# First attention in blocks of four heads and two batches, with half of the output product, the norms and the key products inside it

## The diff under test

Stage A now takes a block of four heads and two batches where it took a pair of heads and four batches; the blocks run in such an order that the first two batches are complete after five blocks. Block 6 (counted from 0) holds the output product of the first four token tiles, blocks 6 and 7 their layer norm and RMS norm and the transposes of the weights and of the normed tokens; the key and value products of these tiles stand between the last units. The output product of the other tiles follows the last unit, between the first query products of stage B; their norms stand between the quantisation of the first keys and the query rotations, their transposes and key products between the first units of stage B. The bias is loaded for four heads at a time, six times in all (twice the bytes of a load of before, which there were eight of). Query weights are read from the whole matrix instead of from a slice loaded for each pair. All roots move from ScalarE's Sqrt and VectorE's reciprocal to GpSimd (add, then power -0.5). The first weight step stands one unit later, the scaling of the quantised weights goes from ScalarE to VectorE, and in stage C the second half's RMS norm and two reductions move from before the first expert unit to behind the first two.

```diff
-        def unit(u):
-
+        ORDER_A = [(0, 0), (0, 1), (1, 0), (2, 0), (3, 0), (3, 1), (2, 1), (1, 1)]
+        LAST_A = len(ORDER_A) - 1
+
+        def unit(s, u):
+
+            four, bh = ORDER_A[s]
             i = 1 if u < 2 else 0
-            return i, u % 2, (i + 1) * P
+            return i, bh, 2 * four + u % 2, (i + 1) * P
...
+        def fresh(s):
+
+            return 0 <= s <= LAST_A and (s == 0 or ORDER_A[s][0] != ORDER_A[s - 1][0])
...
+            def inverse_root(dst, mean, n):
+
+                pool.tensor_scalar(dst, mean, EPS, None, ALU.add).then_inc(ev("eps_added"), 1)
+                roots[0] += 1
+                pool.wait_ge(ev("eps_added"), roots[0])
+                return pool.tensor_tensor(dst, dst, minus_half[:, 0:n], ALU.pow)
+
+            def root_of_variance(half):
+                hs = slice(half * 4, half * 4 + 4)
+                pool.wait_ge(ev("ln2_stats"), half + 1)
+                inverse_root(rstd[:, hs], mv[:, hs, 1], 4).then_inc(ev("ln2_root"), 1)
+
+            def root_of_squares(name, half):
+                hs = slice(half * 4, half * 4 + 4)
+                pool.wait_ge(ev(name + "_sum"), half + 1)
+                inverse_root(rstd[:, hs], ssq[:, hs], 4).then_inc(ev(name + "_root"), 1)
+
+            pool.wait_ge(s_dve0, 16)
...
+            def block_a(s):
                 for u in range(4):
-                    after(lambda h, v: normalise(h * 4 + v, v), hp, u, 1)
-                    if u == 1 and hp:
-                        mask_bias(hp, 0)
-                    if u == 3 and not last:
-                        mask_bias(hp + 1, 1)
+                    if u == 1 and s and fresh(s):
+                        mask_bias(s, 0)
+                    after(normalise, s, u, 1)
+                    if u == 3 and fresh(s + 1):
+                        mask_bias(s + 1, 1)
+                    if (s, u) == (6, 2):
...
+            def load_bias(s, i):
+
+                four = ORDER_A[s][0]
+                src = bias[bass.ts(four, 4), i * P:(i + 1) * P, 0:(i + 1) * P].rearrange("h q k -> q h k")
                 act.dma_start(bias_sb[i][:], src).then_inc(s_bias1 if i else s_bias0, 16)
...
+            def block_a(s):
                 for u in range(4):
-                    after(turned_copy_a, hp, u, 3)
-                    if u == 3 and not last:
-                        q_copy(hp + 1, 0)
-                    after(mix_copy, hp, u, 4)
-                    after(exps, hp, u, 1)
-                    if 5 <= hp < 5 + (GB - HB) // 4:
-                        dequantise_b(hp, u)
-                    if u == 0 and hp:
-                        load_bias(hp, 0)
-                    if last:
-                        continue
-                    if u == 1:
-                        load_queries(hp + 1)
-                    if u == 2:
-                        load_bias(hp + 1, 1)
-                    if u == 3:
-                        q_copy(hp + 1, 1)
-
-            def turned_copy_a(hp, u):
-                if u < 2:
-                    turned_copy(hp, u)
+                    after(turned_copy_a, s, u, 3)
+                    if (s, u) == (6, 2):
+                        act.wait_ge(s_wod, 1)
+                        act.activation(xh[:, halves[0], :], ps[:, 7, :].rearrange("p (t d) -> p t d", d=D),
+                                       ACT.Copy).then_inc(ev("output_copied"), 1)
+                    if u == 3 and s < LAST_A:
+                        q_copy(s + 1, 0)
+                    after(mix_copy, s, u, 4)
+                    after(exps, s, u, 1)
+                    if u == 0 and s and fresh(s):
+                        load_bias(s, 0)
+                    if u == 2 and fresh(s + 1):
+                        load_bias(s + 1, 1)
+                    if u == 3 and s < LAST_A:
+                        q_copy(s + 1, 1)
...
-            act.activation(warm[:], ssq[:, 0:1], ACT.Sqrt, bias=EPS)
-            square_sums("rms2", 1)
...
                     if q == 0 and i == 1:
+                        square_sums("rms2", 1)
                         copy2(0, 1)
                     if q == 0 and i == 3:
...
+            def output_tile(t):
+
+                return xh[:, t, :] if t < T // 2 else ps[:, 2 + t // 2, (t % 2) * P:(t % 2 + 1) * P]
+
+            def norm_statistics(half):
+
+                for t in range(half * 4, half * 4 + 4):
+                    if half:
+                        dve.wait_ge(s_wod, t // 2 * 2 - 1)
+                    else:
+                        dve.wait_ge(ev("output_copied"), 1)
+                    link(dve.bn_stats(stats[:, t, :], output_tile(t)))
+                    ins = dve.bn_aggr(mv[:, t, :], stats[:, t, :])
+                ins.then_inc(ev("ln2_stats"), 1)
+
+            def norm_apply(half):
+
+                hs = slice(half * 4, half * 4 + 4)
+                dve.wait_ge(ev("ln2_root"), half + 1)
+                for t in range(half * 4, half * 4 + 4):
+                    ins = dve.tensor_scalar(xh[:, t, :], output_tile(t), mv[:, t, 0:1], rstd[:, t:t + 1], ALU.subtract, ALU.mult)
+                link(ins)
+                dve.tensor_tensor(y_sb[:, hs, :], xh[:, hs, :], gout_b[:].unsqueeze(1).to_broadcast([P, 4, D]),
+                                  ALU.mult).then_inc(ev("rms1_y"), 1)
+
+            def normalise_rms(name, half):
+
...
-                    weight_step(hp * 8 + 2 * u)
-                    add(hp, u)
-                    after(invert, hp, u, 1)
-                    rowmax(hp, u)
-                    if u == 0 and hp == 0:
+                    after(turned_copy, s, u, 3)
+                    weight_step(s * 8 + 2 * u - 2)
+                    add(s, u)
+                    after(invert, s, u, 1)
+                    rowmax(s, u)
+                    if u == 0 and s == 0:
                         values()
-                    weight_step(hp * 8 + 2 * u + 1)
+                    weight_step(s * 8 + 2 * u - 1)
+                    if (s, u) == (6, 2):
+                        norm_statistics(0)
+                    if (s, u) == (6, 3):
+                        norm_apply(0)
+                    if (s, u) == (7, 1):
+                        normalise_rms("rms1", 0)
 
...
-                dve.wait_ge(ev("dve_chain"), chain[0])
-
-
...
+            kv_max(0, 0, link)
             kv_min(0, 0, link)
+            norm_statistics(1)
             kv_low(0, 0, link)
             kv_ints(0, 0, link)
-            rope_q(0, 0, 0)
-            rope_q(0, 0, 1)
-            rope_q(0, 1, 0)
-            rope_q(0, 1, 1)
-            kv_max(1, 0, link)
-            kv_min(1, 0, link)
+            norm_apply(1)
+            for hd in range(2):
+                for k in range(2):
+                    rope_q(0, hd, k)
+            normalise_rms("rms1", 1)
             for hd in range(2):
                 for k in range(2):
                     rope_q(1, hd, k)
-            kv_low(1, 0, link)
...
+            between = {0: [(kv_low, 1, 0), (kv_ints, 1, 0)], 3: [(kv_max, 0, 1), (kv_min, 0, 1)], 4: [(kv_low, 0, 1), (kv_ints, 0, 1)],
+                       6: [(kv_max, 1, 1)], 7: [(kv_min, 1, 1)], 8: [(kv_low, 1, 1), (kv_ints, 1, 1)]}
...
-            max2(1)
-            min2(1)
...
+                    if q == 0 and i == 0:
+                        max2(1)
+                    if q == 0 and i == 1:
+                        min2(1)
+                        normalise_rms("rms2", 1)
...
+            def queries(s, odd):
+                four, bh = ORDER_A[s]
+                if s == 0:
...
+                pe.matmul(ps[:, 7, :], wq_full[:, bass.ts(2 * four + odd, P)], xnT[:, bh * HALF:(bh + 1) * HALF],
+                          start=True, stop=True).then_inc(s_q, 1)
...
                 for u in range(4):
-                    if u == 3 and hp == 0:
...
-                    ins = pe.matmul(ps[:, 7, t * P:(t + 1) * P], oT[:, hp, t * P:(t + 1) * P], wo_sb[:, hp, :],
-                                    start=False, stop=(t == 3 and hp == PAIRS_A - 1))
-                return ins
+                    if s < LAST_A and u == 2:
+                        queries(s + 1, 0)
+                    after(mix, s, u, 3)
+                    if s < LAST_A and u == 3:
+                        queries(s + 1, 1)
+                    if (s, u) == (2, 0):
+                        turn_query_weights()
+                    if (s, u) == (4, 0):
+                        turn_kv_weights()
+                    if s == 6 and u < 2:
+                        if u == 0:
+                            pe.wait_ge(s_wo, 16)
+                            pe.wait_ge(s_oev, 20)
+                            pe.wait_ge(s_qev, 14)
+                        for t in (2 * u, 2 * u + 1):
+                            ins = attention_output(t, 7)
+                        if u:
+                            ins.then_inc(s_wod, 1)
+                    if s == 7 and u < 2:
+                        turn_output_weights(u)
...
+            turn(LAST_A, 1)
+            mix(LAST_A, 1)
```

(103 more changed lines are left out.)

454 lines of the change are left out of this document (210 added, 244 removed).

## What the kernel has to compute

```python
# first attention (stage A)
q = (layernorm(x) @ Wq) * DH**-0.5 ; kv = layernorm(x) @ Wkv
sim = q @ concat(null_k, k).T + concat(null_bias, attn_bias)      # causal and padding mask
y = layernorm(softmax(sim) @ concat(null_v, v) @ Wo) * g_out
# second block: attention (stage B), experts (stage C)
xn = rms(y, g1)
q, k, v = xn @ qgroup(w_q).T, qgroup(xn @ qgroup(w_k).T), qgroup(xn @ qgroup(w_v).T)
o = softmax(rope(q) @ rope(k).T / sqrt(128) + causal) @ v
h = y + o @ qgroup(w_o).T
hn = rms(h, g2)
for e in range(8):
    up = silu(hn @ qgroup(w1[e]).T) * (hn @ qgroup(w3[e]).T)
    moe += rw[:, e:e+1] * (up @ qgroup(w2[e]).T)                  # rw: the two largest gates
out = x + h + moe
```

## The kernel as it stood

| | before |
|---|---|
| median of 3 runs | 439.97 us (436.72 to 440.62) |
| profiled execution | 438.15 us, span 436.4 us |
| PE busy | 362.5 us (83%) |
| DVE busy | 318.2 us (73%) |
| ACT busy | 245.3 us (56%) |
| POOL busy | 159.4 us (37%) |
| PE weight loads | 289.5 us (66%) |

### Profiler output for the unedited kernel

The page is one execution under the profiler, slowest core; times in us unless marked ns, Lnnn a source line. Parts: engine busy times, 40 slices in busy tenths (PEclk is TensorE's granted clock), DMA queues, the critical chain, the costliest instruction groups (busy, mean ns, idle before and its releaser), DMA issues.

```text
span 436.4 us, 7611 instructions
## 1 busy us (share of the span) xinstructions
PE 362.5 (83%) x2626; PEld 289.5 (66%) x2626; DVE 318.2 (73%) x834; ACT 245.3 (56%) x751; POOL 159.4 (37%) x122
## 2 busy tenths in 40 slices
PE   2957988878989877476969589968598999999996
PEld 1645655645668865345758478858487878888885
DVE  6488698867673467998787974537859989986564
ACT  2367677769895547255748336456646524536431
POOL 2134554565554012746685766221250040130000
PEclk9989899999999998696989979989999999999999
DMA  6711011011100110000000003004103100000001
GB/s 175 211 33 27 29 32 42 20 34 35 44 15 2 39 47 2 0 2 0 2 0 1 2 1 115 13 2 126 44 0 86 42 2 0 2 2 1 2 9 41
DMA packets 20869, 13.93 MB, mean 32 GB/s; under 512 B 2392, under 2 KB 19936, under 8 KB 20832
## 3 DMA queue, kind: packets, MB, share of 16 engines
q1 hardware_dynamic: 16016, 10.25, 8.2%
q10 hardware_dynamic: 4816, 3.21, 2.5%
HBM read 12.92 MB, written 0.52 MB: 31 GB/s over the span
## 4 chain that ended last, share of the span: by engine, by line
PE 48%; DVE 20%; POOL 11%; issue 9%; ACT 7%; SPq 3%; DMA 1%; DVEq 0%; POOLq 0%; ACTq 0%
PE ps L1294 4%; PE ps L1608 4%; PE ps L1616 4%; DVE px L812 4%; PE ps L1311 4%; POOL px L354 3%; POOL px L385 3%; PE ps L1583 3%; PE ps L1488 3%; PE ps L1587 3%; POOL qrT L380 3%; PE ps L1588 2%; PE ps L1584 2%; PE ps L1276 2%; PE ps L1613 2%
## 5 line engine op out<-in xcount | busy, mean ns | idle before, releaser
L354 POOL TENSOR_TENSOR px<-px,rec 128x1024 f32<-128x1024 f32 (+1 forms) x32 | 52.0, 1626 | 66.9 <-DVE rec L825 66.9
L701 ACT ACTIVATE oT<-ps,weight_stat 128x512 f32<-128x512 f32 x56 | 38.2, 686 | 50.6 <-PE ps L1584 50.4
L467 ACT ACTIVATE px<-px,negm 128x129 f32<-128x129 f32 (+1 forms) x128 | 56.7, 450 | 12.0 <-DVE negm L820 11.6
L1187 DVE SCALAR_TENSOR_TENSOR oT<-ps,weight_stat,oT 128x512 f32<-128x512 f32 x56 | 41.7, 749 | 22.8 <-ACT oT L701 19.3
L385 POOL TENSOR_TENSOR px<-px,rec 128x1024 f32<-128x1024 f32 (+1 forms) x16 | 30.4, 1902 | 36.6 <-DVE rec L1015 36.6
L1311 PE MATMUL ps<-pt,v_sb 128*64 128x128 f32 x384 | 28.0, 280 | 14.9 <-DVE pt L833 9.7
L1311 PEld LDWEIGHTS ps<-pt,v_sb 128*64 128x64 f32 x384 | 20.7, 136 | 26.6 <-DVE pt L833 16.1
L812 DVE CUSTOM_DVE_ANT_0 px<-ps,bias 128x128 f32<-128x128 f32 (+1 forms) x128 | 37.9, 352 | 0.0
L1294 PE MATMUL ps<-identf,px 128*128 128x128 f32 x192 | 29.2, 291 | 4.1 <-POOL px L354 4.0
L833 DVE COPY pt<-ps 128x512 f32<-128x512 f32 x32 | 22.0, 689 | 13.6 <-PE ps L1294 13.4
L1294 PEld LDWEIGHTS ps<-identf,px 128*128 128x128 f32 x192 | 22.5, 148 | 12.8 <-issue 9.6
(11 more groups left out here) (244 smaller groups left out, 956.3 us busy)
## 6 DMA issues: line engine op xcount, KB each, us to landing
wraw<-in_L_ffn_w SPq DMA_DIRECT2D x12, 192.0 KB, 2.7
bias<-in_fside_16xSxS ACTq DMA_DIRECT2D x7, 256.0 KB, 2.7
bias<-in_fside_16xSxS ACTq DMA_DIRECT2D x7, 128.0 KB, 2.2
k_rot<-in_L_ffn_w SPq DMA_DIRECT2D x2, 448.0 KB, 3.4
kv_sb<-in_L_ffn_w SPq DMA_DIRECT2D x2, 448.0 KB, 3.4
kv_sb<-in_L_ffn_w SPq DMA_DIRECT2D x4, 192.0 KB, 3.2
x_sb<-in_x SPq DMA_DIRECT2D x2, 256.0 KB, 3.0
wq_full<-in_L_cond_Wq SPq DMA_DIRECT2D x1, 512.0 KB, 4.7
```

What stands on the lines that cost most here:

```text
L354: pool.tensor_tensor(px[u][:, :, 0:W], px[u][:, :, 0:W], rec[u][:].unsqueeze(2).to_broadcast([P, 4, W]), ALU.mult).then_inc(s_norm, 1)
L467: ins = act.activation(px[u][:, k, 0:W + 1], px[u][:, k, 0:W + 1], ACT.Exp, bias=negm[u][:, k:k + 1], scale=-1.0, accum_out=sums[u][:, k:k ...
L701: act.activation(gate[n % NBUF], ps[:, 2 * (n % 2), :], ACT.Silu, scale=st[n // (2 * FG) % 2][:, 2, s:s + 1]).then_inc(ev("gate_ready"), 1)
L1187: dve.scalar_tensor_tensor(out=up[n % NBUF], in0=ps[:, 2 * (n % 2) + 1, :], scalar=st[n // (2 * FG) % 2][:, 2, FG + s:FG + s + 1], in1=gat ...
```

## Expected

It took stage A as a ring nearly filled by TensorE, followed by a stretch of dependencies where the change acts most. Terms -10 + 5 + 5 + 1 - 2.5 - 4 gave -5.5 us, taken as -7.5: 432.5 us, between 423 and 442.

## On the chip

Run time went up by 0.88%.

The changed kernel took 443.01 us (442.24 to 444.45) beside 439.0 us for the kernel before: the ratio is 1.0088 with a 95% interval of 1.005 to 1.0127. So it is slower by 0.9%.

The account below looks back on a forecast made before the run.

Parts of the forecast that it names:

- The stretch behind stage A: From stage A's last product to stage B's first row maximum: an estimated 31 us instead of 41, 10 us less.
- The 5 us given back in stage B: Stage B's first units inherit two quantisation passes, four key products and their copies: 5 us more.
- Before the experts: Reductions and the norm leave the gate of the first expert unit, root tables no longer loaded there: 4 us less.
- The moved transposes, key products and norm work add about 5 us to blocks 6 and 7: In stage A, blocks 6 and 7 take about 5 us more for this moved work.
- 1 us, for the bias: Stage A's bias waits, up to 2 us at a new pair, become rarer but longer: 1 us more.
- The start: First addition no longer waits for weight loads that end with a 3.75 us transfer: 2.5 us less.
- The last 2 us: From the -5.5 us sum to -7.5 us, since the stretch behind stage A leaves TensorE idle less.
- The strongest way to the other side: Norm chain in blocks 6 and 7 and doubled bias loads stall stage A: 18 us more, 445 us; slower 0.16.

## Afterwards

### Why the prediction was wrong

The prediction was 432.5 us, 7.5 us faster; the change is 4 us slower (443.0 us). The main cause is stage A: I had counted 3.5 us more for it and its start, and it ended 18.0 us later (164.7 us instead of 146.7 us): 0.3 us came at the start, 6.0 us in blocks 0 to 5 and 11.8 us in blocks 6 and 7. All that was won behind it, 13.0 us, was less than that.

**The stretch behind stage A: right in size, in part by luck.** I had forecast 31 us from the last product of stage A to the first row maximum of stage B, 10 us less; it was 30.4 us, 10.8 us less. I had added up VectorE's order in the new program, and VectorE was indeed busy for 22.0 of the 30.3 us. But the chain that ended last runs through GpSimd for 8.1 us of them (rotations of keys and queries, a root), and GpSimd had no term in the sum. The 5 us given back in stage B were 3.9 us.

**Before the experts: right in sign, too small.** I counted 4 us; it was 8.8 us before the first expert unit less 2.7 us in stage C, so 6.2 us. With this part alone the kernel before took 432.97 us instead of 439.5 us. Most of it is the order (two reductions and a norm no longer ahead of the first expert unit): with the roots on GpSimd alone it took 437.04 us and the distance fell by 1.5 us only.

**"The moved transposes, key products and norm work add about 5 us to blocks 6 and 7": the step that failed.** These blocks grew by 11.8 us. The sum had no term for the first half's output product, and gave no reason for it. Its work is the same before and after, but its place is not: TensorE was busy for 19.2 of the 21.6 us of block 6, and the product there costs 6.0 us (20.4 us with it, 14.4 us without it, the norms being late in both). In the kernel before it lay in the last pair, where the pipeline runs out, at about 2.2 us, an estimate that no run tests. From the start of block 6 to the first row maximum of stage B the kernel before took 74.9 us and the changed one 75.9 us: the overlap as a whole was worth nothing against the old order. That this is because the old order already hid the half that hides is argued from the 2.2 us, and not shown.

**Hand-overs were not priced.** Blocks 0 to 5 took 6.0 us more, where I had counted 1 us, for the bias. The query weights' transposes, 0.62 us of TensorE in block 2, had no term. They go through the bank (of PSUM, where TensorE writes) that the next query products need, and ScalarE empties it behind a unit's exponentials; TensorE stood 3.7 us, ran at about half its clock for 3.5 us behind it, and block 2 took 4.7 us more. With these transposes behind stage A it took 14.8 us instead of 19.3 us. In the last block two copies of 0.57 us on ScalarE stood ahead of the copy that TensorE waited for; with the order turned round the last block took 21.2 us instead of 23.9 us, while with the query weights late alone it had stayed at 24.0 us. The bias is not behind this: the wait on it inside the blocks, 5.9 us in all before and counted by me as 1 us worse, was gone. Block 3 took 1.7 us more whether the query weights were late or not, and why stays open.

**The start: counted as 2.5 us less, it was 0.3 us more.** I took away one wait, for the weight loads, and did not look at what stood right behind it: ScalarE's first copy of the normalised tokens began at 11.54 us instead of 9.06 us, 2.5 us later. It waited for the last of seven small loads, which landed at 10.17 us instead of 8.79 us, and then for a table load of 1.28 us, which before had come in with the first root. The root itself, 0.21 us on ScalarE and 0.20 us on VectorE before and 1.67 us on GpSimd now, was just hidden behind these two: the tokens were transposed at 11.1 us. With the root put back and the small loads issued ahead of the large ones (and the query weights late and the copies reordered) the first row minimum of stage A came at 20.5 us instead of 22.7 us. How late the small loads land also differs between runs of the same kernel: in a later set it started at 26.5 us and took 447.9 us. Whether the chip or the larger bias loads behind them make them late was not tested.

**The last 2 us had no row.** My terms summed to -5.5 us, and I took -7.5 us since the stretch behind stage A leaves TensorE idle less. No run shows such a gain: the stretches add up to the 4.9 us between the spans without it.

**The strongest way to the other side came nearest.** I had named the norm chain's hand-overs and doubled bias loads, 18 us more in stage A and 445 us, with a chance of 0.16 for slower. The 18 us came, and the time was near it; but that is half luck, since the causes were mostly others: hand-overs, though the largest one lay in block 2 and not in the norm chain, no waits on the bias in the blocks, and the product in block 6.

The best kernel of the study is the kernel before with the part behind stage B: 432.97 us, 1.6% faster than before.

### What to carry to other kernels

Work that fills a stage's idle shares must be priced where it lands: in a ring where one engine is busy nearly all the time, most of its time is paid (here 6.0 of 7.7 us), while where the pipeline runs out it may cost less (here an estimated third), so ask first what the old order already hid. Every piece that passes through a shared buffer or a second engine's queue costs up to the time from the hand-over to that engine's next free place in its program order, here 3.7 us for 0.6 us of work, and TensorE came out of the stand at about half its clock. When a wait is taken away, find the event that would have ended it next, before counting the gain.

### What the hardware showed that I had not expected

VectorE and GpSimd held each other up. The four RMS multiplications of the first half, float32 from SBUF to SBUF, took 2.50 us in block 7 beside a GpSimd multiplication (timeline of the changed kernel):

```profile
144.43 2.50 DVE L899 TENSOR_SCALAR xh<-y_sb,rstd 128x128 f32<-128x128 f32 x4
144.49 1.98 POOL L384 TENSOR_TENSOR px<-px,rec 128x1024 f32<-128x1024 f32 x1
```

and its chain splits them:

```profile
144.43 0.44 DVE xh L899 x2
144.87 1.60 issue
146.47 0.47 DVE xh L899 x2
```

The chain counts two, then VectorE stood 1.60 us with no semaphore to wait for, and went on at 146.47 us, the moment at which the GpSimd instruction ended (144.49 + 1.98). The Trainium skill (SBUF — State Buffer, "Who interferes with whom") says that the two engines share a port pair under an exclusive lock, which VectorE needs in its two-port modes (`tensor_scalar` can enter them), and that whoever issues second blocks for the whole instruction; the trace agrees, though GpSimd here started after the first of the four had begun. At the three other places of this line in the same trace the four took 2.91, 2.29 and 2.90 us, and each time VectorE went on when the GpSimd instruction beside it ended (186.58, 301.53 and 322.23 us); the first of these lies on the chain behind stage A. No run here moved a GpSimd instruction away, so the lock itself is argued from these coincidences.

The table load took 1.28 us each time it appeared, as the Trainium skill has it (ScalarE: Activation LUTs, "What ACT_TABLE_LOAD costs": 1283 ns). What costs is where it falls: the first one ran at 0.81 us before, while the engine waited for x, and at 10.25 us after, behind the wait for the small loads.
